# Second state-space stage: the logarithm as a product of five squares, half of the products of B and u on GpSimd, and two function tables a chunk

## What was changed

In the second state-space stage only:

1. The polynomial of degree 10 is written as a product of five factors (a e + b)^2 + c. ScalarE computes the five squares, VectorE multiplies them up in five operations instead of eleven. delta and delta times u follow at s = 14 (before, at s = 15).
2. ScalarE also copies B into SBUF (`keep_b`, one more copy of 512 columns a state). The product of B with block 1 of delta times u is made by GpSimd from that copy (`second_bu`) and goes to SBUF; VectorE keeps the product of block 0, and writes it over B in PSUM.
3. The gate is first copied, and its Silu is taken later, together with the Silu of u at s = 7 (`open_gates`); behind it the table set that holds the exponential and the logarithm is loaded by hand. The table is so changed twice a chunk.

```diff
...
     return [float(c) for c in fit.convert(kind=np.polynomial.Polynomial).coef]
+def log1p_factors():
+    coefs = log1p_coefficients()
+    roots = [z for z in np.roots(coefs[::-1]) if z.imag > 0]
+    assert 2 * len(roots) == LOG1P_DEGREE and coefs[-1] > 0
+    scale = coefs[-1] ** (1.0 / LOG1P_DEGREE)
+    return scale, [(float(-scale * z.real), float((scale * z.imag) ** 2)) for z in roots]
+def at_least(eng, sem, value):
+    if not isinstance(value, int) or value > 0:
+        eng.wait_ge(sem, value)
 class Norm:
...
         parts = [sb(f"ssm_parts{i}", [LOW, CH], BF16) for i in range(2)]
         part2 = sb("ssm_second_part", [LOW, CH], BF16)
         rest = sb("ssm_rest", [LOW, 2, CH])
-        soft = None if first else sb("soft", [P, DB, 3, CH])
+        soft = None if first else sb("soft", [P, DB, 5, CH])
+        log1p_bias = None if first else sb("log1p_bias", [P, LOG1P_DEGREE // 2])
+        b_sb = None if first else sb("b_rows", [P, 2, CH])
         ssm = sb("ssm", [rows, CH])
         c_sb = sb("c_rows", [P, 2, CH])
         bu = sb("b_times_u", [P, 2, CH])
...
         pre_mm = sem(f"{name}_projection_ready")
         pre_ev = sem(f"{name}_projection_kept")
         soft_step = sem(f"{name}_softplus_step")
+        gate_open = sem(f"{name}_gates_open")
         poly_step = sem(f"{name}_log1p_step")
-        log1p = log1p_coefficients()
+        log1p_scale, log1p = log1p_factors()
+        FACTORS = len(log1p)
+        squared = sem(f"{name}_log1p_square_ready")
+        b_kept = sem(f"{name}_b_kept")
+        pool_bu = sem(f"{name}_second_bu_ready")
         taps_at = ((4, 5), (6, 7)) if first else ((4,), (5,))
...
             sp.dma_start(w_out[:, :, :], w["out_proj"].rearrange("(e p) o -> p e o", p=P)).then_inc(loaded, 16)
             sp.dma_start(vec[:, :], w["vectors"]).then_inc(loaded, 16)
+        SLOT = (1, 3, 4, 1, 3)
+        SQUARES = {0: (0, 1, 2), 1: (3, 4)}
+        FACTORS_AT = {0: (0, 1), 1: (2, 3), 2: (4,)}
         def schedule(eng, body):
             body(0, 0, False, True)
...
                 if s < 2:
                     pe.wait_ge(part_step, at(b, half, 4, 4))
                 if prior:
-                    pe.wait_ge(h_ready, at(b, half, 2 * STATES, 2 * (s - 1)))
+                    pe.wait_ge(h_ready, at(b, half, 2 * STATES, 2 * (s - 1) if first else 2 * (s - 2) + 1))
                 pe.matmul(b_bank[s % 2][:, :], lhsT=select[:, s, :], rhs=parts[half][:, :], start=True, stop=True).then_inc(b_ready, 1)
                 if prior or s == 1:
                     pe.wait_ge(c_kept, at(b, half, STATES, s))
...
             def keep_gate(b, half, m):
                 act.wait_ge(pre_mm, at(b, half, PRE, m + 3))
-                act.activation(gate[half][:, m, :], p_bank[m][:, :], ACT.Silu).then_inc(pre_ev, 1)
+                act.activation(gate[half][:, m, :], p_bank[m][:, :], ACT.Silu if first else ACT.Copy).then_inc(pre_ev, 1)
             def keep_u(b, half, d):
                 act.wait_ge(pre_mm, at(b, half, PRE, 5 + d))
...
                     act.wait_ge(soft_step, at(b, half, 2, 1))
                     act.activation(soft[:, :, 2, :], soft[:, :, 1, :], ACT.Exp, scale=-1.0).then_inc(soft_step, 1)
+            def square(b, half, n):
+                act.wait_ge(soft_step, at(b, half, 2, 2))
+                if n >= 3:
+                    act.wait_ge(poly_step, at(b, half, FACTORS, n - 1))
+                act.activation(soft[:, :, SLOT[n], :], soft[:, :, 2, :], ACT.Square, scale=log1p_scale,
+                               bias=log1p_bias[:, n:n + 1]).then_inc(squared, 1)
+            def keep_b(b, half, s):
+                act.wait_ge(b_ready, at(b, half, STATES, s + 1))
+                at_least(act, pool_bu, at(b, half, STATES, s - 1))
+                act.activation(b_sb[:, s % 2, :], b_bank[s % 2][:, :], ACT.Copy).then_inc(b_kept, 1)
+            def open_gates(b, half):
+                act.wait_ge(pre_ev, at(b, half, PRE, 4))
+                act.activation(gate[half][:, :, :], gate[half][:, :, :], ACT.Silu).then_inc(gate_open, 1)
+                act.preload_act_table_set("natural_log_exp_and_others")
             def decays(b, half, s, prior):
                 if s == 0:
...
                 if k == 4:
                     keep_gate(b, half, 0)
                     keep_gate(b, half, 1)
-                for d in range(DB):
-                    if k == u_at[d]:
-                        keep_u(b, half, d)
+                if first:
+                    for d in range(DB):
+                        if k == u_at[d]:
+                            keep_u(b, half, d)
+                elif k == u_at[1]:
+                    keep_u(b, half, 0)
+                    keep_u(b, half, 1)
+                    open_gates(b, half)
                 if k == rows_at + 2:
                     keep_rows(b, half)
                 if k in (rows_at + 3, rows_at + 4):
                     keep_parts(b, half, k - rows_at - 3)
                 if k == rows_at + 4:
                     keep_step(b, half)
+                if not first and k > rows_at + 4:
+                    for n in SQUARES.get(k - rows_at - 5, ()):
+                        square(b, half, n)
             def post(b, half, k):
                 if k == 6:
...
             def body(b, half, has_post, has_pre):
                 for s in range(STATES):
+                    if not first and s + 1 < STATES:
+                        keep_b(b, half, s + 1)
+                    elif not first and has_pre:
+                        keep_b(*after(b, half), 0)
                     act.wait_ge(c_ready, at(b, half, STATES, s + 1))
                     if s >= 2 or has_post:
                         act.wait_ge(hc_ready, at(b, half, 2 * STATES, 2 * (s - 1)))
...
             if not first:
                 act.wait_ge(loaded, LOADS)
+                act.preload_act_table_set("natural_log_exp_and_others")
                 act.activation(a_neg[:, :, :], a_log[:, :, :], ACT.Exp).then_inc(setup, 1)
             act.wait_ge(setup, SETUP)
             for k in range(STATES):
                 pre(0, 0, k)
             if not first:
                 decays(0, 0, 0, False)
+                keep_b(0, 0, 0)
             schedule(act, body)
             for k in range(STATES):
                 post(BATCH - 1, 1, k)
         @block.gpsimd
         def _(pool):
+            def second_bu(b, half, s):
+                pool.wait_ge(b_kept, at(b, half, STATES, s + 1))
+                if s == 0:
+                    pool.wait_ge(delta_ready, at(b, half, 2, 2))
+                at_least(pool, h_ready, at(b, half, 2 * STATES, 2 * (s - 1)))
+                pool.tensor_tensor(bu[:, s % 2, :], du[half][:, 1, :], b_sb[:, s % 2, :], ALU.mult).then_inc(pool_bu, 1)
             def body(b, half, has_post, has_pre):
                 for s in range(STATES):
+                    if not first and s + 1 < STATES:
+                        second_bu(b, half, s + 1)
                     pool.wait_ge(c_kept, at(b, half, STATES, s + 1))
                     for d in range(DB):
                         pool.wait_ge(h_ready, at(b, half, 2 * STATES, 2 * s + d + 1))
                         if s >= 2 or has_post:
                             pool.wait_ge(summed, at(b, half, 2 * STATES, 2 * (s - 2) + d + 1))
                         pool.tensor_tensor(hc[:, s % 2, d, :], h[:, s % 2, d, :], c_sb[:, s % 2, :], ALU.mult).then_inc(hc_ready, 1)
+                    if not first and s == STATES - 1 and has_pre:
+                        second_bu(*after(b, half), 0)
             pool.memset(x_in[:, :, 0:TAPS - 1], 0.0).then_inc(setup, 1)
...
                 pool.affine_select(out=select[:, :, :], in_=select[:, :, :], pattern=[[-1, 2 * STATES], [0, P]],
                                    compare_op=ALU.not_equal, fill=1.0, base=-2 * STATES * k,
                                    channel_multiplier=1).then_inc(setup if k == 2 else select_step, 1)
+            if not first:
+                second_bu(0, 0, 0)
             schedule(pool, body)
         @block.vector
...
                     dve.wait_ge(part_step, at(b, half, 4, 2))
                     dve.tensor_tensor(rest[:, 1, :], rest[:, 0, :], part2[:, :], ALU.subtract).then_inc(rest_step, 1)
-            def softplus(b, half, first_k, end_k):
-                e, q = soft[:, :, 2, :], soft[:, :, 1, :]
-                for k in range(first_k, end_k):
-                    if k == 0:
-                        dve.wait_ge(soft_step, at(b, half, 2, 2))
-                        dve.tensor_scalar(q, e, log1p[LOG1P_DEGREE], None, ALU.mult).then_inc(poly_step, 1)
-                    elif k <= LOG1P_DEGREE:
-                        dve.wait_ge(poly_step, at(b, half, LOG1P_DEGREE + 1, k))
-                        dve.scalar_tensor_tensor(q, q, log1p[LOG1P_DEGREE - k], e, ALU.add, ALU.mult).then_inc(poly_step, 1)
-                    else:
-                        dve.wait_ge(poly_step, at(b, half, LOG1P_DEGREE + 1, LOG1P_DEGREE + 1))
```

(54 more changed lines are left out.)

## The program it belongs to

```python
xr = x @ w_in
u0, res = xr[..., :D_INNER], xr[..., D_INNER:]          # D_INNER = 256
u = silu(causal depthwise conv over 4 steps of u0 + conv_b)
x_dbl = u @ w_xproj
delta = softplus(x_dbl[..., :DT_RANK] @ w_dt + b_dt)
Bm, Cm = x_dbl[..., DT_RANK:DT_RANK+16], x_dbl[..., DT_RANK+16:]
A = -exp(A_log)
def step(h, inp):                                       # h: 256 x 16
    d_t, b_t, c_t, u_t = inp
    h = exp(d_t[..., None] * A) * h + (d_t * u_t)[..., None] * b_t[:, None, :]
    return h, einsum('bdn,bn->bd', h, c_t)
y = (scan(step) + u * Dp) * silu(res)
return y @ w_out
```

## Baseline

| what | value |
|---|---|
| median of 3 runs | 6421.09 us (6418.64 to 6422.05) |
| the profiled execution | 6416.75 us, span 6415.0 us |
| PE, DVE, ACT, POOL busy over the whole span | 87%, 67%, 61%, 49% |
| the second state-space stage | about 2034 to 2790 us of the span, 756 us |
| in that stretch: PE, DVE, ACT, POOL busy | 527.45, 678.89, 412.95, 353.45 us |
| function table loads on ACT, 2234 to 2590 us (four chunks) | 32, of 1283 ns each |
| scans on DVE (line 658), 2234 to 2590 us | 1192 to 1292 ns mean by form |

### Its profile

The page is one execution under the profiler, slowest core; times in us unless marked ns, Lnnn a source line. Parts: engine busy times, 40 slices in busy tenths (PEclk is TensorE's granted clock), DMA queues, the critical chain, the costliest instruction groups (busy, mean ns, idle before and its releaser), DMA issues. The chain is left out here.

```text
span 6415.0 us, 168706 instructions
## 1 busy us (share of the span) xinstructions
PE 5582.1 (87%) x68448; PEld 2964.3 (46%) x68448; DVE 4269.9 (67%) x6118; ACT 3930.9 (61%) x7279; POOL 3112.6 (49%) x2540
## 2 busy tenths in 40 slices
PE   6888899979996777659999999999899999999997
PEld 2333333333332222225555555555555555555654
DVE  3989311156674998977776677776677767677775
ACT  4433344426664565547777777777777777777776
POOL 2555100030002444456666666666666666666664
PEclk8999899979998788789999999999999999999998
DMA  0000000011000000022223222222222232222222
GB/s 23 1 0 0 27 0 0 0 43 21 15 8 4 0 1 0 0 95 61 61 62 84 58 58 74 71 59 57 79 60 62 61 84 57 59 74 68 59 62 61
DMA packets 180525, 267.98 MB, mean 42 GB/s; under 512 B 40960, under 2 KB 67279, under 8 KB 178895
## 3 DMA queue, kind: packets, MB, share of 16 engines
q1 hardware_dynamic: 179790, 257.63, 15.3%
HBM read 42.99 MB, written 12.78 MB: 9 GB/s over the span
## 5 line engine op out<-in xcount | busy, mean ns | idle before, releaser
L1861 POOL TENSOR_TENSOR d_units<-d_rotated,d_inverse_norms 128x512 f32<-128x512 f32 x768 | 966.9, 1283 | 1089.3 <-ACT d_inverse_norms L2138 1089.3
L2289 DVE TENSOR_TENSOR d_rotated<-d_p_bank,d_rotary 128x1024 f32<-128x1024 f32 x768 | 940.7, 1225 | 810.7 <-ACT d_squares L2120 697.8
L1909 PE MATMUL d_p_bank<-d_w_qkv,d_x 128*128 128x512 f32 x2304 | 1208.4, 613 | 71.0 <-DMA d_w_qkv<-in_d_wqkv 39.2
L2120 ACT ACTIVATE d_squares<-d_p_bank 128x512 f32<-128x512 f32 x768 | 825.1, 1074 | 365.2 <-PE d_p_bank L1909 364.5
L1854 POOL TENSOR_TENSOR d_rotated<-d_rotated 128x512 f32<-128x512 f32 x768 | 966.7, 1273 | 152.4 <-DVE d_rotated L2289 152.0
L557 POOL TENSOR_TENSOR c_state_times_c<-c_state,c_c_rows 128x512 f32<-128x512 f32 x256 | 347.1, 1377 | 407.6 <-DVE c_state L658 328.8
L1921 PE MATMUL d_t_bank<-ident,d_units 128*128 128x128 f32 x3072 | 422.6, 277 | 119.7 <-ACT d_q_turned L2147 89.2
L1921 PEld LDWEIGHTS d_t_bank<-ident,d_units 128*128 128x128 f32 x3072 | 341.7, 141 | 391.3 <-issue 259.8
L1383 ACT ACTIVATE q_probs<-q_t_bank 128x512 f32<-128x512 f32 (+3 forms) x768 | 341.6, 491 | 242.8 <-PE q_t_bank L1276 173.4
L1458 DVE TENSOR_REDUCE q_piece_max<-q_s_bank 128x1 f32<-128x512 f32 (+3 forms) x608 | 375.5, 658 | 171.3 <-PE q_s_bank L1249 82.4
L2292 DVE TENSOR_REDUCE d_square_sums<-d_squares 128x8 f32<-128x512 f32 x768 | 487.5, 676 | 0.0
(11 more groups left out here) (344 smaller groups left out, 10331.1 us busy)
## 6 DMA issues: line engine op xcount, KB each, us to landing
d_v_windows<-d_v SPq DMA_DIRECT2D x1152, 128.0 KB, 2.4
d_v_windows<-d_v SPq DMA_DIRECT2D x768, 64.0 KB, 2.0
d_w_qkv<-in_d_wqkv SPq DMA_DIRECT2D x36, 256.0 KB, 4.7
q_q_all<-q_parts_dram SPq DMA_DIRECT2D x128, 64.0 KB
rotary_of_layers<-d_rotated SPq DMA_DIRECT2D x5, 1024.0 KB, 3.9
d_rotary<-rotary_of_layers SPq DMA_DIRECT2D x10, 512.0 KB, 4.5
q_parts_dram<-q_q_parts SPq DMA_DIRECT2D x8, 384.0 KB, 10.0
d_w_o<-in_d_wo SPq DMA_DIRECT2D x6, 512.0 KB, 6.3
```

Of the source, the lines that this page charges most:

```text
L1861: pool.tensor_tensor(unit_qk[:, n, :, :].rearrange("p h d -> p d h"), rot[:, n, 0, :].rearrange("p (d h) -> p d h", h=8), inv_n[:, 8 * n:8 ...
L1909: pe.matmul(p_b[n % 2][:, :], lhsT=xs[i % 2][:, :], rhs=w_qkv[:, n * LANES:n * LANES + LANES], start=True, stop=True).then_inc(proj, 1)
L2120: act.activation(sq[:, n % 2, :].rearrange("p (h d) -> p d h", h=8), p_b[n % 2][:, :].rearrange("p (d h) -> p d h", h=8), ACT.Square).then ...
L2289: dve.tensor_tensor(out, x, turn, ALU.mult).then_inc(rope_ready, 1)
```

## On the chip

The kernel now needs 3.9% more time.

The changed kernel takes 6665.81 us (6664.44 to 6681.89), the one before 6419.86 us in the same comparison: the ratio is 1.0393, with a 95% interval of 1.0381 to 1.0405. It is slower by some 246 us.

The account below looks back on a forecast made before the run. VectorE was taken to bound the second stage, then GpSimd: 66.1 us busy plus about 10 idle gives 76 us a chunk instead of 89. Eight chunks save 104 us, less about 10 for contention: 6421 - 94 = 6327 us, between 6285 and 6375.

Parts of the forecast that it names:

- VectorE set the pace before: Second state-space stage: VectorE, busy 80.23 us of an 89 us chunk, is the longest engine, and GpSimd mostly waits for its scans.
- The 89 us that the prediction took for a chunk: Second state-space stage before the change: a chunk's length, with VectorE busy 80.23 us and idle 9 us.
- The 76 us forecast for the new chunk: Second state-space stage: GpSimd's 66.1 us busy plus about 10 us idle, 13 us less than 89.
- the chunk shortens until another engine is as long: Second state-space stage: work leaving VectorE shortens the chunk until GpSimd, at 66.1 us, is the longest engine.
- 10 us of idle time: GpSimd in a chunk of the second stage: allowance for two-state buffers, bunched VectorE work and ScalarE's queue order.
- the copy at the head of ScalarE's queue: Second stage: ScalarE's copy of B stands ahead of what VectorE and GpSimd wait for; counted within about 10 us idle.
- GpSimd's products would cost 1377 ns, 66.1 us a chunk: Second stage: GpSimd gains 16 products a chunk, making 48, each costing what the others did.
- 10 had been set aside for contention: Whole kernel: about 10 us taken off the 104 us gain for GpSimd's added work contending with VectorE's operations.
- VectorE would lose 20.0 us of work a chunk, down to 60.2: Second stage: 16 products of 678 ns leave, 10.9 us, and polynomial operations, 9.1 us, from 80.2 us busy.
- TensorE would stay near 64.6 us at a granted clock of 0.79: Second stage: TensorE's busy time a chunk and its clock stay as before the change.
- The way to the other side: GpSimd contention: all 48 products at 2251 ns, chunk 108 us, kernel 6573 us; slower by over 0.2% given 0.03.
- ScalarE with 59.5 us a chunk: Second stage: 51.4 us plus copies 9.5 and squares and Silu 6.3, less six table loads, 7.7 us.

## Looking back

### Why the prediction was wrong

6327 us was forecast, between 6285 and 6375, and 6665.81 us was measured: the wrong direction. The main cause is that moving one product of B to GpSimd closed a ring of hand-overs through TensorE, ScalarE and GpSimd, which each of the 16 states of a chunk of 512 columns has to go round once, in 7.6 us on the mean. Sixteen such laps are a chunk of 122.6 us, where one took 93.4 us before.

**That VectorE set the pace before: right in the main.** With the squares, the gates and the two tables a chunk alone the kernel took 6333.92 us instead of 6417.27. That is 10.4 us a chunk (83.35 / 8), where the prediction had taken 9.1 us off VectorE for the shorter polynomial. In the trace VectorE's work fell by 7.7 us a chunk and its idle time by 2.8. The 89 us that the prediction took for a chunk, with VectorE busy for 80.2, were misread: whole chunks took 93.4 us, with VectorE busy for 84.5. The 76 us forecast for the new chunk did not rest on it; with 93.4 as the start the same sum gives some 6292 us, so this error did not make the miss.

**That the chunk shortens until another engine is as long: this step failed.** It took the chunk as the longest of four sums of busy time plus 10 us of idle time. In the changed kernel GpSimd is idle for 49 of 122.6 us, and no engine is busy for more than 82.7. What sets the pace is the order of the queues. TensorE spreads B of state s+2 behind its sums over state s; ScalarE copies B and only then C; GpSimd makes the product of B ahead of the products with C; and the next sums wait for those. Before, neither ScalarE nor GpSimd had a part in B: it went from TensorE to VectorE, two states ahead, and VectorE waited for it 18.8 us in 356. In the changed kernel GpSimd waited 357.9 us for ScalarE's copy of B in the stage's loop of some 970 us. The prediction named the copy at the head of ScalarE's queue, and counted it as a little idle time instead of following it around. Three measurements show the ring:

- With the product alone moved, and the old polynomial and tables, the kernel took 6657.31 us, as slow as with everything. The squares, gates and tables, worth 83 us without the ring, are worth nothing within it.
- With B spread ahead of the sums, and the work the same, the changed kernel took 6439.45 us. That one place in TensorE's queue is worth 226 of the 246 us.
- With GpSimd's product of B behind its products with C it took 6557.56 us, and with ScalarE's copy of C ahead of its copy of B as well 6479.38 us. So the ring can be opened at other places too. GpSimd's order alone did not do it: the products with C still waited for ScalarE's copy of C, that stood behind the copy of B, and that came behind the sums.

**That GpSimd's products would cost 1377 ns, 66.1 us a chunk: mis-sized.** In the changed kernel they took 1700 ns (with C) and 1295 ns (of B), 75.1 us a chunk. With the ring open by the early spread of B they take 1764 and 1404 ns; 32 x 1.764 + 16 x 1.404 = 78.9 us. Those 12.8 us are 102 us in eight chunks, where 10 had been set aside for contention. But they do not by themselves explain why the kernel with the ring open stays at 6439 us and not at 6327. With B spread early and GpSimd's products with C first, both at once, the products took 73.0 us a chunk, and the kernel 6460.67 us. A chunk takes 97.5 to 98.5 us in these two kernels, and GpSimd idles for 21 to 24 of them, where 10 had been allowed. What sets that idle time, between engines that share buffers of two states, stays open; no run took it apart.

**That VectorE would lose 20.0 us of work a chunk, down to 60.2: mis-sized.** It lost 10.9, from 84.5 to 73.7 us. Some 6 us are operations that got longer. The five factors take 1976 ns on the mean where the polynomial's operations took 1645, the addition that makes delta 2170 where it took 1225, and the block-1 scans, now with their term in SBUF, 1418 and 1369 where they took 1192 and 1252 with the term in PSUM (the block-0 scans, which changed the other way, fell from 1258 and 1292 to 1220 and 1280). Some 3.5 us more come from adding up durations: operations that follow one another without a wait overlap a little, and the durations made 90.4 us a chunk before for 84.5 busy, but 76.0 for 73.7 in the changed kernel.

**That TensorE would stay near 64.6 us at a granted clock of 0.79: missed.** Over six chunks it was busy for 68.0 us a chunk at 0.80 before, and for 82.7 at 0.73 in the changed kernel. The lower clock has a share in the loss that no run separates: in one lap of the ring, of 8.63 us, eight matmuls that stand ahead of the sums took 5.17 us at a granted clock of 0.51 at first, and in the next, of 6.94 us, 3.60. It is not the ring's cause: in that lap of 6.94 us the granted clock was 1.00, and sixteen of those are 111 us already.

**The way to the other side was named as GpSimd's products at their longest, 2251 ns, and 6573 us.** They do get longer, 1700 ns on the mean, but the loss lies elsewhere: in the lap of 6.94 us GpSimd works 4.7 and stands still for 2.3, waiting for ScalarE's copy of B.

**ScalarE with 59.5 us a chunk: right.** It was 57 to 60 us.

### What to carry to other kernels

Before work is moved to an idle engine, follow the value through every queue that it now passes, with what stands ahead of it in each, back to where it starts. If the path returns to its start within one turn of the loop, a turn can't be shorter than that lap, however idle the engines are. A buffer of two states gives no slack when the order in one queue makes the refill of the one wait for the use of the other; moving a single producer forward in its queue can be worth more than the work that was saved.

### What the runs showed of the hardware

How long GpSimd's product takes depends on what VectorE reads at the same time. In the kernel before, a pair of GpSimd's products began beside a scan that reads one operand in PSUM, and took 2.50 us:

```profile
2369.51 1.25 DVE L658 TENSOR_TENSOR_SCAN c_state<-c_decays,c_carry,c_b_bank 128x512 f32<-128x512 f32 x1
2369.67 2.50 POOL L557 TENSOR_TENSOR c_state_times_c<-c_state,c_c_rows 128x512 f32<-128x512 f32 x2 [3.10 <-DVE c_state L658]
```

In the changed kernel a pair whose second product met a scan with both operands in SBUF took 3.42 us, 1.27 for the first product and 2.15 for the second:

```profile
2340.34 1.27 POOL L627 TENSOR_TENSOR c_state_times_c<-c_state,c_c_rows 128x512 f32<-128x512 f32 x1
...
2341.30 1.40 DVE L748 TENSOR_TENSOR_SCAN c_state<-c_decays,c_b_times_u 128x512 f32<-128x512 f32 x1
```

The Trainium skill, "SBUF — State Buffer", section "Who interferes with whom", states that a VectorE instruction with two SBUF inputs contends with a GpSimd instruction that reads SBUF, that the shared port pair is an exclusive lock, and that the order of issue decides who waits. The trace agrees in the size: the scan began 0.3 us ahead of the second product and ended 1.1 us after that one's start, and the second product is longer than the first by 0.88 us.

There was one scan a state with both operands in SBUF before the change as well, that of block 0; now it is that of block 1. So what the change moved is when such a scan meets GpSimd's products; that this is why they got longer is argued, not shown. With GpSimd's products with C ahead of its product of B, and the same operands, the products with C took 1430 ns on the mean and the block-1 scans 1218 and 1277 ns, against 1700, 1418 and 1369 ns in the changed kernel.

TensorE's granted clock in the stage was 0.79 before, 0.71 in the changed kernel (busy 667 of 1020 us, in short pieces between waits), and 0.79 again with B spread first. The 512 matmuls of the sums, a link of the ring, were busy for 333.91 us before, 395.06 in the changed kernel and 352.22 with B spread first.
